# Attention prologue: the bias awaited by itself, batch 0's features in four banks, identity matmuls in idle time, and one feature product among the values

**Profile.** The page is one execution under the profiler, slowest core; times in us unless marked ns, Lnnn a source line. Parts: engine busy times, 40 slices in busy tenths (PEclk is TensorE's granted clock), DMA queues, the critical chain, the costliest instruction groups (busy, mean ns, idle before and its releaser), DMA issues.

```text
span 1205.4 us, 24551 instructions
## 1 busy us (share of the span) xinstructions
PE 1095.9 (91%) x9076; PEld 945.9 (78%) x9076; DVE 511.4 (42%) x1047; ACT 697.6 (58%) x1253; POOL 624.8 (52%) x631
## 2 busy tenths in 40 slices
PE   4889999999983239999999999999999999999996
PEld 3667777777762139999999999999999999999995
DVE  3345656565435843333433433333333334334332
ACT  3365565555522426666666666666666666666653
POOL 2124334443320243776676567667657766765634
PEclk9999999999995559999999999999999999999998
DMA  3012222221221122444344444435444443444323
GB/s 87 14 46 84 64 85 80 78 64 50 67 78 55 41 85 66 90 94 100 84 90 104 91 85 94 98 83 94 99 91 90 94 99 84 88 105 89 69 28 35
DMA packets 101572, 94.12 MB, mean 78 GB/s; under 512 B 12288, under 2 KB 95360, under 8 KB 101504
## 3 DMA queue, kind: packets, MB, share of 16 engines
q0 software_dynamic: 24576, 33.57, 17.6%
q1 hardware_dynamic: 76928, 59.63, 16.5%
HBM read 67.73 MB, written 25.43 MB: 77 GB/s over the span
## 4 chain that ended last, share of the span: by engine, by line
PE 57%; issue 4%; DVE 3%; POOL 2%; ACT 1%; DMA 0%; POOLq 0%; ACTq 0%
PE out_ps L1224 27%; PE hidden_ps L1216 27%; PE xT_ps L1203 2%; POOL out_x L921 1%; POOL x_rows L910 1%; POOL w_lo L902 1%; DVE top_at L1090 1%; DVE affinity L1092 0%; DVE top L1086 0%; DVE over_e_max L1054 0%; PE hidden_ps L1180 0%; ACT over_n_exp L965 0%; DVE over_e L1056 0%; PE xT_ps L1185 0%; DVE over_n L1075 0%
## 5 line engine op out<-in xcount | busy, mean ns | idle before, releaser
L1128 DVE TENSOR_TENSOR h_lo<-hidden,h_hi 128x512 fp32r<-128x512 f32 x256 | 196.3, 767 | 476.1 <-ACT h_hi L1006 476.1
L1001 ACT ACTIVATE hidden<-hidden_ps,consts_now 128x512 f32<-128x512 f32 x256 | 176.4, 689 | 209.5 <-PE hidden_ps L1216 206.6
L902 POOL TENSOR_TENSOR w_lo<-w_in,w_hi 128x512 fp32r<-128x512 f32 x128 | 181.3, 1491 | 223.7 <-ACT w_hi L953 223.1
L1224 PE MATMUL out_ps<-w_hi,h_lo 128*128 128x256 f32 x1024 | 289.4, 283 | 0.0
L1224 PE MATMUL out_ps<-w_hi,h_hi 128*128 128x256 f32 x1024 | 288.4, 282 | 0.9 <-DVE h_lo L1128 0.9
L1224 PE MATMUL out_ps<-w_lo,h_hi 128*128 128x256 f32 x1024 | 289.0, 282 | 0.0
L921 POOL DMA_INDIRECT out_x<-o_rows,slot_row x128 | 200.5, 1566 | 62.7 <-issue 32.8
L1216 PE MATMUL hidden_ps<-ex_hi,w_hi 128*128 128x512 f32 x512 | 208.4, 407 | 1.5 <-DVE ex_lo L1122 1.5
L1224 PEld LDWEIGHTS out_ps<-w_hi,h_hi 128*128 128x128 f32 x1024 | 195.0, 190 | 12.3 <-DVE h_lo L1128 1.3
L1216 PE MATMUL hidden_ps<-ex_lo,w_hi 128*128 128x512 f32 x512 | 203.2, 397 | 0.0
L1224 PEld LDWEIGHTS out_ps<-w_lo,h_hi 128*128 128x128 f32 x1024 | 195.0, 190 | 10.4
(11 more groups left out here) (135 smaller groups left out, 1478.0 us busy)
## 6 DMA issues: line engine op xcount, KB each, us to landing
w_in<-in_w SPq DMA_DIRECT2D x256, 128.0 KB, 2.3
recip_rows<-slot_index_scratch SPq DMA_DIRECT2D x64, 128.0 KB, 2.7
x_in<-in_x SPq DMA_DIRECT2D x16, 256.0 KB, 2.9
x_scratch<-x SPq DMA_DIRECT2D x32, 128.0 KB, 1.7
out_x<-x_out SPq DMA_DIRECT2D x16, 256.0 KB, 2.2
b<-in_b SPq DMA_DIRECT2D x16, 128.0 KB, 2.9
x_rows<-x_scratch,slot_row POOLq DMA_INDIRECT x128, 2.8
out_x<-o_rows,slot_row POOLq DMA_INDIRECT x128, 3.8
```

What stands on the lines that cost most here:

```text
L902: pool.tensor_tensor(w_lo[odd][:, m, :], w_in[m % W_RING][:, :], w_hi[odd][:, m, :].bitcast(F32), ALU.subtract).then_inc(w_done, 1)
L1001: act.activation(hidden[k % 2][:, :], hidden_ps[k % 2][:, :], ACT.Gelu_apprx_tanh, bias=consts_now[odd][:, r:r + 1]).then_inc(gelu_done, 1)
L1128: dve.tensor_tensor(h_lo[k % 4][:, :], hidden[k % 2][:, :], h_hi[k % 4][:, :].bitcast(F32), ALU.subtract).then_inc(h_done, 1)
L1224: ins = pe.matmul(out_ps[h][t // 2][:, (t % 2) * D:(t % 2) * D + D], x[k % 4][:, t * P:t * P + P], w[odd][:, m, D:2 * D], start=(m == 0 an ...
```

**Old kernel.**

| what | value |
|---|---|
| time, median of 3 runs | 1203.62 us (1203.1 to 1209.01) |
| the profiled execution's own time | 1207.38 us |
| its span | 1205.4 us |
| TensorE busy (PE) | 1095.9 us, 91% of the span |
| ScalarE busy (ACT) | 697.6 us, 58% |
| GpSimd busy (POOL) | 624.8 us, 52% |
| VectorE busy (DVE) | 511.4 us, 42% |
| PE busy in 0:60, by windows | 38.8 us |
| PE busy in 100:400 | 263.0 us |

**Computes.**

```python
def feature_map(x):                                   # per head of 16: 32 features
    z = einsum('nshd,ed->nshe', x, fm_w) + fm_b
    return concatenate([exp(z), exp(-z)], axis=-1)

def attention(ctx, x):                                # 16 batches, 120 keys, 256 queries, width 256
    v = k = feature_map(ctx); q = feature_map(layernorm(x))
    attn = softmax(einsum('nqhd,nkhd->nhqk', q, k) / 16, axis=-1)
    return einsum('nhql,nlhd->nqhd', attn, v).reshape(16, 256, 512) @ fc_w.T + fc_b

x = x + tanh(g_xattn) * attention(ctx, x)
x = x + tanh(g_ffn) * experts(layernorm(x))           # Sinkhorn routing, 16 experts, top 64 rows each
```

**Change tried.** The scaled bias `fc_b` is loaded earlier, with the gates, and counted on their semaphore, so that its scaling waits for the gates and no longer for the large weights. Batch 0's four feature groups go to four different banks (`bank_a`, `bank_b` and the two of the maxima, none of them in use yet), and wait only for the bank's earlier use by the context. TensorE multiplies the identity by itself 5, 7 and 9 times, into the bank of the sums, ahead of and between batch 0's transposes. In every iteration feature group 0 is multiplied between the two halves of the values instead of after them and the router, and ScalarE takes it before those values.

```diff
+        first_banks = (bank_a, bank_b, max_ps[0], max_ps[1])
+        def z_bank(b, g):
+            return first_banks[g] if b == 0 else bank_a
...
             sp.dma_start(log_temp[:, :], dram["log_temp"].partition_broadcast(P)).then_inc(gates_in, 16)
+            sp.dma_start(fc_bias[:, :], dram["fc_b"].partition_broadcast(P)).then_inc(gates_in, 16)
...
             load(2)
-            sp.dma_start(fc_bias[:, :], dram["fc_b"].partition_broadcast(P)).then_inc(weights_in, 16)
...
-            act.wait_ge(gates_in, 3 * 16)
+            act.wait_ge(gates_in, 4 * 16)
...
-                act.activation(feat[b % NF][:, g, :], bank_a[:, 0:N + KC], ACT.Exp,
+                act.activation(feat[b % NF][:, g, :], z_bank(b, g)[:, 0:N + KC], ACT.Exp,
...
                         if there(i):
                             exponents(i, 0)
+                        if there(i + 2):
+                            take_features(i + 2, 0)
                         if there(i - 1):
                             take_values(i - 1, 1)
-                        if there(i + 2):
-                            take_features(i + 2, 0)
...
-                pe.wait_ge(a_emptied, A_USE["z", g, b])
+                pe.wait_ge(a_emptied, A_USE["z", g if b > 0 else 0, b])
...
-                    ins = pe.matmul(bank_a[:, 0:N + KC], m[:, w, :], x[:, k, :], start=(n == 0), stop=(n == 2))
+                    ins = pe.matmul(z_bank(b, g)[:, 0:N + KC], m[:, w, :], x[:, k, :], start=(n == 0), stop=(n == 2))
...
-                pe.wait_ge(weights_in, 3 * 16)
+                pe.wait_ge(weights_in, 2 * 16)
...
+            def warm_up(n):
+                for _ in range(n):
+                    pe.matmul(sum_ps[:, 0:P], ident[:, :], ident[:, :], start=True, stop=True)
             pe.wait_ge(made, 4)
+            warm_up(5)
...
                             turn_ctx(i + 2, 1 if there(i) else 0)
+                            if i + 2 == 0:
+                                warm_up(7)
                             turn_x(i + 2)
+                            if i + 2 == 0:
+                                warm_up(9)
...
                             values(i - 1, 1, 0)
+                        if there(i + 2):
+                            features(i + 2, 0)
+                        if there(i - 1):
                             values(i - 1, 1, 1)
                         if there(i - 3):
                             route(i - 3, 0)
-                        if there(i + 2):
-                            features(i + 2, 0)
...
             dve.wait_ge(act_const, 2)
-            dve.wait_ge(weights_in, 3 * 16)
+            dve.wait_ge(gates_in, 4 * 16)
```

**Estimate beforehand.** TensorE was taken to run alone in a chain with ScalarE and VectorE for the first 63 us, and to be nearly always busy later. Savings of 6 + 11 + 8 = 25 us gave 1178 us, range 1168 to 1192.

**Effect.** The kernel now needs 1.3% less time.

The changed kernel takes 1189.24 us (median of 4 runs, 1187.39 to 1190.84), the kernel before in the same session 1204.56 us. The ratio is 0.9867, with a 95% interval of 0.9843 to 0.9890: faster by 1.3%, or 15.3 us. The forecast was 1178 us (1168 to 1192).

A forecast was written before the change was run, and what follows sets the result against it.

The forecast's parts named there:

- The start: Batch 0's inputs and features: bias awaited by itself saves about 2.8 us, four banks 3.4 us; together 6.2 us.
- The new place of the feature product: Steady state: TensorE's transpose of the maxima no longer waits 0.76 us for feature 0's exponential; about 8 us saved.
- The clock: Iterations -1 and 0: busy TensorE reaches its higher level from about 14 us on, saving 5 and 6 us: 11 us.
- a bound elsewhere: Iterations -1 and 0: vector and scalar work bounds them, so TensorE's level hardly matters; 1188 to 1191 us, no chance given.
- a clock that stays low until the old point: Early iterations: TensorE's level rises no sooner than in the kernel before; about 1189 us, no separate chance given.
- The slower outcome: Product among the values waits, or later copy stops TensorE, 1.5 us in 16 batches, clock low: about 1210 us; slower 0.03.

**Why the prediction was right, and where it was wrong.**

The direction and the range held: the kernel became 15.3 us faster (ratio 0.9867, 0.9843 to 0.9890), where 25 us were forecast. The main cause of the gain is twofold: about 7.5 us from a shorter way to batch 1's features at the start, and 8.3 us from a feature product that no longer makes TensorE wait in each batch. Some 9 us of the forecast did not come, because TensorE's clock rose as intended and fell again. Below, iteration -1 is the one that makes the row maxima of batch 0 and the features of batch 1, and iteration 0 the one after it, with the first scores.

- **The start, forecast at 6.2 us: right.** The forecast was 2.8 us for a bias that no longer waits behind the router's weights, and 3.4 us for four features in four banks. The first feature product began 2.45 us earlier (14.32 to 11.87 us) and batch 1's transposes 7.49 us earlier (22.54 to 15.05). In the same kernel without identity products, and so at the lower clock level, the two began at 11.86 and 16.72 us: 2.46 us from the bias and 3.36 us from the banks, together 5.8 us from the waits alone, and 1.7 us more from the clock. The bias and the banks were not undone one at a time; their shares are read from these starts.
- **The new place of the feature product, forecast at 8 us: right, and for the reason given.** From iteration 1's context transposes to the last, the kernel before took 225.9 us and the changed one 217.6, so 8.3 us less. With this product alone put back behind the values the stretch was 225.9 us again, TensorE's 13 waits of about 0.76 us before the transpose of the maxima were back, and the time was 1196.0 us, 6.8 us more than with it among them. ScalarE's later copy of the values stopped nothing that the traces show: TensorE's list of waits has no new one in the attention.
- **The clock, forecast at 11 us: this is the step that failed.** It said that the identity products, the transposes and four features back to back would keep TensorE busy from about 8 to 15 us without a real gap, bring the upper level from about 14 us on, and save 5 and 6 us in iterations -1 and 0. The level did rise, and before the features (products of 0.33 us instead of 0.52). But there were gaps, and the step took for granted that the level would stay. TensorE stood still for 1.14 us before the features, 0.88 us before batch 1's transposes and 1.33 us before the second maxima, and at 18.5 us it was at the lower level again: 16 products of the maxima went from 1.15 to 2.07 us, the granted clock from 1.00 to 0.50. Between the starts of iterations -1 and 1 the gap to the kernel before grew only from 7.49 to 9.45 us, so by 2.0 us; and as two executions without any identity products gained 0.6 and 4.4 us over the kernel before in this stretch, even these 2.0 us cannot be credited to them.
- **That the missing gain is this fall, and not a bound elsewhere, was shown.** With identity products also in the pauses of those two iterations, which is only more work, the feature products stayed at 0.33 us, iteration 1 began 11.1 us earlier than in the changed kernel, and the time was 1176.7 us (ratio 0.9770, 0.9745 to 0.9795). The two iterations then took 13.2 and 15.2 us, where the kernel before took 18.7 and 22.9: 5.4 and 7.7 us saved, or 13.1 us for the 11 forecast. So the size was about right, if anything small, for a clock that stays up; what failed is that it stays.
- **What the 21 identity products of the change earn by themselves is not shown by the time.** Without them the kernel took 1189.7 us against 1189.2, and timed side by side 1186.5 against 1184.5, with intervals that overlap.
- **Luck.** The forecast had put 1189 us on a clock that stays low until the old point, and 1189.2 was measured. That is a coincidence: the clock rose, fell at 18.5 us, and rose again before 53 us, where the kernel before had it at 62.8; and the start gave more than its 6 us. The slower outcome, a wait of 1.5 us in each of 16 batches with the clock low, was put at about 1210 us, which does not follow from its own terms: 24 us more and the 6 us of the start less give about 1221 us, or 1213 if the 8 us come as well. No such waits came.

The Trainium skill, page "TensorE: Matmul & The Clock Gate", section "What's actually happening", puts it as "the default state is throttled, and activity releases the throttle". The traces agree: without the identity products the first features took 0.52 us a product, with them 0.33.

Arithmetic: 7.5 + 2.0 + 8.3 = 17.7 us by the last transposes, rounded. The span ended 16.9 us earlier, as what follows these transposes took 916.1 us instead of 915.3. The medians are 15.3 us apart; the profiled execution of the kernel before was 2.8 us above its median, the changed kernel's 1.1. Timed again in a second session, the medians were 18.7 us apart; one execution's moment of the clock's rise moved the start of iteration 1 by 3.8 us in the one pair compared.

**What to carry to other kernels.**

Idle-time matmuls pay only as far as they reach: whoever lifts TensorE's clock at the start must look at what the engine does in the iterations after it, and fill those pauses too, or the lift is gone before it has earned much. Before pricing the upper level, list the pauses that will remain. For a steady pipeline, look for the same short wait once per batch (13 times 0.76 us here): moving an operation ahead of independent work that lasts longer than the wait took it out whole, and nothing was seen to wait for what was moved back.

**What the runs showed of the hardware that was not expected.**

- Pauses of about 1 us were enough for the level to fall: in the changed kernel it fell at 18.5 us, after pauses of 1.14, 0.88 and 1.33 us since 10.7 us. With the later two filled by identity products it stayed up, although the one before the features was 1.40 us there. Pauses of this size do not always bring it down: the kernel before waits 1.27 us at 68.10 us and its products stay at 0.34 us. What makes the difference is not shown.
- Two executions of the kernel without identity products agreed to 0.02 us until 45.8 us; then the clock was up in one at 45.8 us and still down in the other at 54.4 us, which moved iteration 1 by 3.8 us. A trace's difference of 3 us in such a stretch is no evidence by itself.
- The granted clock in these profiles is not to be trusted ahead of a trace's first drop: in the kernel without identity products the window from 10 to 15 us shows 1.00 while the products take 0.52 us. The Trainium skill, page "TensorE: Matmul & The Clock Gate", section "Seeing it yourself", warns that the trace's clock events have been "observed to be unreliable"; these rows agree. The duration of a known product is the safer sign.
